# Experts' first layer of a token mixture: 192 features as chunks of 128 and 64 doubled rows in place of two chunks of 96

### What is the reference?

```python
def reference(x, txt, ...):
    h = embed_patches(x, ...)                  # 32 images x 49 patches, 192 features
    h = concatenate([h, txt], axis=1)          # 81 tokens per image
    h = h + attention(layernorm(h), ...)
    x = layernorm(h); x = x + attention2(layernorm1(x), ...)
    t = layernorm2(x).reshape(-1, 192)         # 2592 tokens
    top_val, top_idx = top_k(t @ gate_w.T + gate_b, 2)
    score = softmax(top_val)
    for e in range(8):                         # each token needs two of the eight
        he = gelu(t @ w1[e].T + b1[e])         # 192 -> 768
        ye = he @ w2[e].T + b2[e]              # 768 -> 192
        out = out + cw[:, e:e+1] * ye
    return h + x + out
```

### What does the change do?

The first layer's 192 features are cut into a chunk of 128 and one of 64. The second chunk is doubled to 128 rows, in the weights by the host and in the tokens by a second fetch of features 128 to 191, so that one matmul multiplies the high and the low part of the tokens by the high part of the weights (`x_both`); the matmul for the low part of the weights holds two rows of ones against the bias in high and low part (`x_ones`). Each 128x256 block of the first layer takes five matmuls instead of six. VectorE makes `x_both` with a sign vector (`lower`) and copies 64 rows for `x_ones`. The bias is loaded apart, split at the start of the second block (one instruction on ScalarE, one on VectorE, which waits for it), and put in place by 16 small DMAs. The score and the output row move from the end of a row to its front; consumers count two fetches per tile. The diff is cut to its core.

```diff
@@ -144,11 +152,11 @@
 
 
 
-        w1 = sb("w1", [KC + 1, EXPERTS * W1_SIZE], F16)
+        w1 = sb("w1", [KX, EXPERTS * W1_SIZE], F16)
         w2 = sb("w2", [TILE, EXPERTS * W2_SIZE], F16)
         w1_parts = w1[:, :].rearrange("k (e p c n) -> k e p c n", e=EXPERTS, p=2, c=CHUNKS)
         w2_parts = w2[:, :].rearrange("k (e p c n) -> k e p c n", e=EXPERTS, p=2, c=HIDDEN_CHUNKS)
-        w1_whole = sb("w1_whole", [KC + 1, CHUNKS, HIDDEN])
+        w1_whole = sb("w1_whole", [KX, CHUNKS, HIDDEN])
         w2_whole = sb("w2_whole", [TILE, HIDDEN_CHUNKS, DIM])
 
         with ExitStack() as attention:
...
@@ -225,9 +233,12 @@
 
 
         b2 = sb("b2", [TILE, EXPERTS, DIM])
-        picked = sb("picked", [TILE, SLOTS, SUBS, ROW])
-        x32 = sb("x32", [KC, 2, CHUNKS, WIDE])
-        xs = sb("xs", [KC + 1, 2, 2, CHUNKS, WIDE], F16)
+        picked = sb("picked", [TILE, SLOTS, SUBS, ROW + TOP_K])
+        x32 = sb("x32", [KX, 2, CHUNKS, WIDE])
+        x_hi = sb("x_hi", [KX, 2, CHUNKS, WIDE], F16)
+        x_lo = sb("x_lo", [KX, 2, WIDE], F16)
+        x_both = sb("x_both", [KX, 2, WIDE], F16)
+        x_ones = sb("x_ones", [TOP_K + 2, 2, WIDE], F16)
         h32 = sb("h32", [TILE, 2, THIRDS, PER_THIRD, WIDE])
         hs = sb("hs", [TILE, 2, 2, THIRDS, PER_THIRD, WIDE], F16)
         y = sb("y", [TILE, 2, SUBS, DIM])
...
@@ -460,21 +474,29 @@
             sp.wait_ge(w_lo_ready, 3 * BLOCKS)
 
             def load_expert(e):
-                sp.dma_start(w1_whole[0:KC], t["e1"][e, 0:KC]).then_inc(whole_in, 16)
-                sp.dma_start(w1_whole[KC:KC + 1], t["e1"][e, KC:KC + 1]).then_inc(whole_in, 16)
+                sp.dma_start(w1_whole[:, :, :], t["e1"][e]).then_inc(whole_in, 16)
                 sp.dma_start(w2_whole[:, :, :], t["e2"][e]).then_inc(whole_in, 16)
 
             load_expert(0)
             for name, tile in (("affine", affine), ("gate", w_gate), ("before", before), ("iota", iota),
-                               ("region", region), ("dest", dest), ("padding", padding), ("jota", jota)):
+                               ("region", region), ("dest", dest), ("padding", padding), ("jota", jota),
+                               ("affine_x", affine_x), ("lower", lower), ("b1", b1_in)):
                 sp.dma_start(tile[:], t[name]).then_inc(route_in, 16)
             with sp.Fori(1, EXPERTS) as e:
                 sp.wait_ge(lo_ready, e)
                 load_expert(e)
 
+            sp.wait_ge(lo_ready, EXPERTS)
+            sp.wait_ge(b1_ready, 1)
+            for e in range(EXPERTS):
+                for part in range(2):
+                    row = TOP_K + part
+                    sp.dma_start(w1_parts[row:row + 1, e, 1, 1].rearrange("k (c n) -> k c n", c=BIAS_CUT),
+                                 b1_16[e * BIAS_CUT:(e + 1) * BIAS_CUT, part]).then_inc(b1_in_place, 16)
+
             sp.wait_ge(route_in, 16 * ROUTE_LOADS)
             sp.dma_start(by_two(t["out"][TOKENS:TOKENS + WIDE, :]),
-                         padding[:, :, 0:DIM]).then_inc(out_done, 16)
+                         padding[:, :, META:ROW]).then_inc(out_done, 16)
             for c in range(IMAGES // COMBINE):
                 sp.wait_ge(res_done, (c + 1) * COMBINE)
                 sp.dma_start(t["out"][c * COMBINE * SEQ:(c + 1) * COMBINE * SEQ].rearrange("(b s) d -> s b d", s=SEQ),
...
@@ -498,7 +520,9 @@
 
                 if known is None or known >= SLOTS:
                     sp.wait_ge(ys_out[u], quad * (16 * SUBS))
-                sp.dma_start(picked[:, u], by_two(t["routed"][bass.ds(row[0], WIDE), :])).then_inc(picked_in[u], 16)
+                rows = t["routed"][bass.ds(row[0], WIDE), :]
+                sp.dma_start(picked[:, u, :, 0:ROW], by_two(rows)).then_inc(picked_in[u], 16)
+                sp.dma_start(picked[:, u, :, ROW:], by_two(rows[:, META + KX:ROW])).then_inc(picked_in[u], 16)
 
             tiles(sp, fetch, row_i, (EXPERTS * REGION,))
 
...
@@ -770,13 +794,14 @@
 
             def split(e):
 
-                act.wait_ge(whole_in, e * 48 + 48)
+                act.wait_ge(whole_in, e * 32 + 32)
                 nc.scalar.activation(w1_parts[:, e, 0], w1_whole[:, :, :], ACT.Copy, scale=W_SCALE)
                 nc.scalar.activation(w2_parts[:, e, 0], w2_whole[:, :, :], ACT.Copy, scale=W_SCALE).then_inc(hi_ready, 1)
 
             for b in range(BLOCKS):
                 if b:
                     act.wait_ge(route_in, 16 * ROUTE_LOADS)
+                    nc.scalar.activation(b1_16[:, 0], b1_in[:, :], ACT.Copy, scale=W_SCALE).then_inc(b1_hi_ready, 1)
                     act.wait_ge(norms_ready, 1)
                 normalize(b, 0, 0)
                 pipeline(act, lambda n, p, known: step(b, n, p, known), lag_of(b), None if b else split)
...
@@ -1146,23 +1174,25 @@
                     .then_inc(tables, 1)
 
 
-            for part in range(2):
-                last = nc.vector.memset(xs[KC:KC + 1, :, part, :, :], 1.0 - part).then_inc(xs_ones, 1)
+            nc.vector.memset(x_ones[TOP_K:TOP_K + 2, :, :], 1.0).then_inc(xs_ones, 1)
 
             def rows_in(j, p, known):
 
                 dve.wait_ge(x_ps, j + 1)
                 for c in range(CHUNKS):
-                    last = nc.vector.tensor_scalar(x32[:, p, c], (ps_a, ps_v)[p][0:KC, c * WIDE:(c + 1) * WIDE],
-                                                   affine[:, 1, 0, c:c + 1], affine[:, 1, 1, c:c + 1],
+                    last = nc.vector.tensor_scalar(x32[:, p, c], (ps_a, ps_v)[p][0:KX, c * WIDE:(c + 1) * WIDE],
+                                                   affine_x[:, 0, c:c + 1], affine_x[:, 1, c:c + 1],
                                                    ALU.mult, ALU.add)
                 last.then_inc(x32_ready, 1)
                 if known is None or known >= 2:
                     dve.wait_ge(h_ps, j * THIRDS + (THIRDS - 2 * THIRDS))
                 dve.wait_ge(x32_ready, j + 1)
-                nc.vector.tensor_copy(xs[0:KC, p, 0], x32[:, p]).then_inc(x_hi_ready, 1)
+                nc.vector.tensor_copy(x_hi[:, p], x32[:, p]).then_inc(x_hi_ready, 1)
+                nc.vector.tensor_copy(x_ones[0:TOP_K, p], x32[0:TOP_K, p, 1])
                 dve.wait_ge(x_hi_ready, j + 1)
-                nc.vector.tensor_tensor(xs[0:KC, p, 1], x32[:, p], xs[0:KC, p, 0], ALU.subtract).then_inc(x_ready, 1)
+                nc.vector.tensor_tensor(x_lo[:, p], x32[:, p, 0], x_hi[:, p, 0], ALU.subtract)
+                nc.vector.scalar_tensor_tensor(out=x_both[:, p], in0=x_hi[:, p, 1], scalar=lower[:, 0:1],
+                                               in1=x32[:, p, 1], op0=ALU.mult, op1=ALU.add).then_inc(x_ready, 1)
 
             def hidden_low(j, p, third):
                 dve.wait_ge(h_hi_ready, j * THIRDS + (third + 1))
...
@@ -1389,12 +1419,13 @@
                 p = u % 2
                 if known is None or known >= 2:
                     pe.wait_ge(x32_ready, j - 1)
-                pe.wait_ge(picked_in[u], quad * 16 + 16)
-                for c in range(CHUNKS):
-                    for s in range(SUBS):
-                        at = (c * SUBS + s) * TILE
-                        last = pe.transpose((ps_a, ps_v)[p][0:KC, at:at + TILE],
-                                            picked[:, u, s, c * KC:(c + 1) * KC], ident[:, :])
+                pe.wait_ge(picked_in[u], quad * 32 + 32)
+                for s in range(SUBS):
+                    pe.transpose((ps_a, ps_v)[p][0:KX, s * TILE:(s + 1) * TILE], picked[:, u, s, META:META + KX], ident[:, :])
+                for s in range(SUBS):
+                    at = (SUBS + s) * TILE
+                    last = pe.transpose((ps_a, ps_v)[p][0:KX, at:at + TILE],
+                                        picked[:, u, s, META + KX:], ident[:, :])
                 last.then_inc(x_ps, 1)
 
             def up(j, u, known, first):
...
@@ -1405,12 +1436,13 @@
                         pe.wait_ge(h32_ready, j * THIRDS + (third + 1 - BANKS))
                     bank = hidden_bank(u, third)
                     for m in range(PER_THIRD):
-                        steps = [(w, x, c) for c in range(CHUNKS) for w in range(2) for x in range(2 - w)]
-                        for i, (w, x, c) in enumerate(steps):
-                            k = KC + 1 - c
+                        steps = ((0, 0, x_hi[:, p, 0]), (0, 0, x_lo[:, p]), (1, 0, x_hi[:, p, 0]),
+                                 (0, 1, x_both[:, p]), (1, 1, x_ones[:, p]))
+                        for i, (w, c, x) in enumerate(steps):
+                            k = x.shape[0]
                             at = (w * CHUNKS + c) * HIDDEN + (third * PER_THIRD + m) * 128
                             last = pe.matmul(bank[:, m * WIDE:(m + 1) * WIDE],
-                                             w1[0:k, bass.ds(first + at, 128)], xs[0:k, p, x, c, :],
+                                             w1[0:k, bass.ds(first + at, 128)], x,
                                              start=(i == 0), stop=(i == len(steps) - 1))
```

(48 more changed lines are left out.)

### Where does the old version spend its time?

How to read it: one execution, slowest core, us unless ns; L and a number is a source line. 1 busy time by engine, 2 the same in 40 slices (tenths; PEclk the granted TensorE clock), 3 DMA queues, 4 the chain that set the end, 5 groups by cost and what they waited for, 6 DMA issues and landing times.

```text
span 1060.6 us, 28763 instructions
## 1 busy us (share of the span) xinstructions
PE 863.3 (81%) x10148; PEld 774.3 (73%) x10149; DVE 707.1 (67%) x2286; ACT 468.0 (44%) x918; POOL 454.8 (43%) x801
## 2 busy tenths in 40 slices
PE   7863887788799995687889888888962799999993
PEld 7863776777688885576777777777861699999993
DVE  6494767676766665368887888878875356556561
ACT  1141335343533332445555555555542265555552
POOL 1021543434344335434645656556564043434343
PEclk9985555555555555556555555555555699999997
DMA  8971111211100000000000000001004033333332
GB/s 272 244 182 36 42 59 45 81 53 45 52 0 0 0 1 1 1 2 7 15 28 10 14 28 12 12 10 31 13 11 142 29 50 58 49 55 49 56 51 25
DMA packets 30154, 49.61 MB, mean 47 GB/s; under 512 B 5585, under 2 KB 22548, under 8 KB 30076
## 3 DMA queue, kind: packets, MB, share of 16 engines
q1 hardware_dynamic: 17431, 37.83, 12.7%
q0 software_dynamic: 11136, 9.55, 6.5%
q10 hardware_dynamic: 1541, 1.62, 0.5%
HBM read 34.26 MB, written 13.50 MB: 45 GB/s over the span
## 4 chain that ended last, share of the span: by engine, by line
PE 37%; issue 23%; POOL 20%; DVE 11%; DMA 4%; ACT 2%; SPq 1%; POOLq 1%; DVEq 0%; ACTq 0%
PE ps_s L1412 10%; POOL p_lo L573 10%; PE ps_q L1292 6%; PE ps_q L1427 4%; PE ps_o L1427 3%; POOL routed L634 3%; DVE mpad L1044 2%; PE ps_o L1300 2%; PE ps_v L1307 2%; POOL rstd_s L609 1%; PE ps_a L1336 1%; PE ps_v L1208 1%; POOL stream L618 1%; DVE qm L1063 1%; DMA pixT<-in_pixT 1%
## 5 line engine op out<-in xcount | busy, mean ns | idle before, releaser
L573 POOL TENSOR_TENSOR p_lo<-probs,p_hi 81x243 f16<-81x243 f32 x256 | 164.7, 674 | 183.4 <-ACT probs L738 182.4
L1292 PE MATMUL ps_q<-aT,w_qk 96*128 96x81 f16 x2304 | 169.5, 271 | 40.6 <-DVE aT L987 26.4
L1292 PEld LDWEIGHTS ps_q<-aT,w_qk 96*128 96x128 f16 x2304 | 158.3, 145 | 52.7 <-DVE aT L987 29.8
L1412 PE MATMUL ps_s<-xs,w 97*128 97x256 f16 (+1 forms) x1008 | 121.1, 280 | 6.7 <-DVE xs L1165 4.8
L1412 PEld LDWEIGHTS ps_s<-xs,w 97*128 (+1 forms) x1008 | 99.9, 100 | 23.7 <-issue 8.7
L1351 PE MATMUL ps_q<-values,p_hi 81*81 81x33 f16 x768 | 107.5, 221 | 8.1 <-POOL p_lo L573 4.2
L1351 PEld LDWEIGHTS ps_q<-values,p_hi 81*81 81x81 f16 x768 | 102.8, 169 | 12.6 <-issue 5.3
L1353 PE MATMUL ps_q<-values,p_lo 81*81 81x17 f16 x768 | 105.5, 209 | 0.0
L1353 PEld LDWEIGHTS ps_q<-values,p_lo 81*81 81x81 f16 x768 | 100.3, 171 | 0.0
L1169 DVE TENSOR_TENSOR hs<-h,hs 128x512 f16<-128x512 f32 x84 | 55.4, 685 | 64.4 <-ACT hs L800 64.4
L649 POOL DMA_INDIRECT out<-ys,picked x56 | 87.0, 1553 | 17.9 <-issue 17.7
(11 more groups left out here) (220 smaller groups left out, 1917.5 us busy)
## 6 DMA issues: line engine op xcount, KB each, us to landing
w_whole<-in_e SPq DMA_DIRECT2D x16, 576.0 KB
pixT<-in_pixT SPq DMA_DIRECT2D x16, 392.0 KB, 9.1
pix<-in_pix SPq DMA_DIRECT2D x16, 360.0 KB
picked<-routed SPq DMA_DIRECT2D x28, 194.0 KB, 2.4
w_center<-in_w_center SPq DMA_DIRECT2D x5, 576.0 KB, 6.7
out<-stream SPq DMA_DIRECT2D x4, 486.0 KB
routed<-padding SPq DMA_DIRECT2D x9, 194.0 KB, 5.2
w_qk<-in_qk SPq DMA_DIRECT2D x2, 576.0 KB
```

The source lines that it names most:

```text
L573: last = tt(p_lo[:, p, r], probs[:, r], p_hi[:, p, r], ALU.subtract)
L1292: last = pe.matmul(ps_q[:, (a * GROUPS + g) * SEQ:(a * GROUPS + g + 1) * SEQ], w_qk16[:, block, w, c, a, g, :], aT[:, p, x, c, :], start=( ...
L1412: last = pe.matmul(bank[:, m * WIDE:(m + 1) * WIDE], w1[0:k, bass.ds(first + at, 128)], xs[0:k, p, x, c, :], start=(i == 0), stop=(i == le ...
```

### How long did it take before?

| what | value |
|---|---|
| median of 3 runs | 1064.34 us (1062.1 to 1064.68) |
| profiled execution | 1062.44 us, span 1060.6 us |
| TensorE busy over the span | 863.3 us (81%) |
| VectorE busy | 707.1 us (67%) |
| ScalarE busy | 468.0 us (44%) |
| GpSimd busy | 454.8 us (43%) |
| granted clock, mean | 0.662 |

### Did it help?

The edit hardly moved the run time (+0.35%).

| what | before | after |
|---|---|---|
| median of 16 runs each | 1063.13 us (1059.47 to 1067.72) | 1066.89 us (1063.79 to 1071.32) |
| ratio after/before, 95% interval | | 1.0035 [1.0019, 1.0051] |
| profiled execution, its span | 1062.44 us, 1060.6 us | 1067.35 us, 1065.5 us |
| first fetch of the experts, from the span's start | 820.67 us | 825.08 us |
| from there to the bias of the second tile | 34.1 us | 30.1 us |

The change makes the kernel slower by 3.7 us, with an interval of 2.0 to 5.4 us. The steps are read from VectorE's addition of the bias, once per tile. First the kernel before, then the changed one; in each the second tile's and the 26th's.

A forecast was written before the change was run, and what follows sets the result against it. The prediction took the ring of the four slots, not TensorE, to bound the experts' steps: 11 us more there, about 4 us back at the stage's ends, under 1 us for the bias, about plus 7, giving 1071 us (1059 to 1079).

The forecast's parts named there:

- the ring of the four slots: Experts' stage: transposes, VectorE's preparation, scaling, indirect DMAs and the fetch they release; predicted to limit steps, without TensorE's first layer.
- the five matmuls would give nothing to the steps: Experts' stage: steps held by the ring of the four slots gain nothing from TensorE's shorter first layer.
- the 19 us that TensorE alone would save: Experts' first layer: 30 matmuls instead of 36, 3.43 us instead of 4.12, saving 19 us over 28 tiles.
- 15.1/2, about 7.6 us: Experts' stage before the change: the ring's least time per step, whatever TensorE does, its 15.1 us spread over two steps.
- 5.5 us from transposes to the end of scaling: First piece of the ring: a tile's transposes at 880.56 us, VectorE's preparation, ScalarE's scaling ending at 886.02.
- 9.7 us from there to the transposes that use the freed slot: Second piece of the ring: scaling's end through indirect DMAs and fetch to the next transposes, 1006.47 to 1016.14 us.
- the ring grows by 1.0 us in two steps: Slots' ring: VectorE's longer preparation adds 0.3 us, the second fetch's later landing 0.5 to 1.0; together about 1.0.
- a step grows by 0.5 us, 11 us in 22 steps: Experts' stage: the longer ring adds 0.5 us to each of some 22 steps that it paces, 11 us more.
- the failed step: The claim that the ring kept a step before the change from being shorter than about 7.6 us.
- the start and the end of the stage give back about 4 us: Experts' stage: first tiles at the low clock and the last three, which wait for no slot, save about 4 us.
- the preparation of the bias costs under 1 us: Preparing the first layer's bias apart was predicted to add under 1 us to the kernel's time.
- the 1071 us forecast: Whole kernel after the change: about plus 7 us, range 1059 to 1079; chance of slower by over 0.3% 0.60.

### Why the prediction named the right cause and doubled its size

The main cause of the slower kernel: the change adds a second fetch of each tile's rows and widens the slot for it, and with that the ring of the four slots (transposes, preparation on VectorE, scaling, two indirect DMAs that add the rows into the output, and the fetch that waits for them) became longer than the work of TensorE, which had paced the steps until then. TensorE's busy share fell from 138.25 to 128.65 of 140 us, and the time of the matmuls that were dropped became idle time. Adding the second fetch, with the room for it in the slot, to the kernel before made it slower by 0.46% [0.27%, 0.64%]; leaving it out of the changed kernel, whose second chunk then held other features in operations of the same shapes, gave 1061.72 us instead of 1066.89.

- **That the five matmuls would give nothing to the steps: right.** The prediction set the 19 us that TensorE alone would save against a ring in which the first layer has no place. With the ring opened, by copying the output rows out of the slot and releasing it before the indirect DMAs, the changed kernel took 1052.05 us and the kernel before, with the same edit, 1063.94: the change is worth 11.9 us once the ring no longer holds it back, and the ring kept all of it. The 19 us were too much even for TensorE alone: the usual shortest step went from 7.36 us to about 6.84 us in the changed kernel with early release, 0.52 less, where 19 us in 28 tiles asks for 0.69.
- **That a step before could not be shorter than 15.1/2, about 7.6 us, whatever TensorE does: wrong, and this is the step that failed.** It added 5.5 us from transposes to the end of scaling and 9.7 us from there to the transposes that use the freed slot. The 9.7 us came from a single passage, at 1006.47 to 1016.14 us of the chain of waits, where the fetch was issued 7.31 us after the scaling ended. Over 19 tiles of the kernel before that piece is 5.89 to 6.44 us, 6.17 on the mean; the tile that the prediction took is an exception, with 7.3 to 7.4 us in all six kernels of this study whose fetch waits for the indirect DMAs. With the 2.36 us that a fetch took in the chain, from its issue to the transposes, the ring needs 5.46 + 6.17 + 2.36 = 14.0 us in two steps, 7.0 a step, and TensorE's 7.37 was the limit: 15 of the 24 steps of before took 7.36 or 7.37 us, less than the 7.6 that were called the least. Releasing the slot early in the kernel before changed nothing (ratio 0.9992 [0.9965, 1.0019]). Two rows of the profile of before show a usual passage, a scaling that ends at 870.94 and the fetch it releases 5.95 us later; the transposes at 880.56 us come 3.67 us after that issue:

```profile
870.14 0.80 ACT L809 ACTIVATE ys<-y,picked 128x192 f32<-128x192 f32 x2 [2.98 <-DVE y L1176]
...
876.89 0.33 SPq L501 DMA_DIRECT2D picked<-routed  x1
```

- **That the ring grows by 1.0 us in two steps: about right, a little low.** After the change the pieces are 5.83, 6.22 and 3.29 us on the mean of 19 tiles, 15.3 together, 1.3 us over the 14.0. Of that 0.37 us (0.31 without one long tile) lies between transposes and scaling, where VectorE's operations run 1.0 us instead of 0.69. The other 0.9 lies between the first fetch's issue and the transposes. About half of it goes with the wider slot, in which a single fetch already took 2.85 us to the transposes instead of 2.36, and half with the second issue, which comes 0.72 us later. The indirect DMAs aren't slowed by the added packets: they landed after 3.5 us on the median in both kernels.
- **That a step grows by 0.5 us, 11 us in 22 steps: wrong by the failed step.** The first 0.7 us of growth, from 14.0 to TensorE's 2 x 7.37, went into spare time. A step grew by 0.21 us, 5.0 us in 24 steps. That the steps became longer at all, as forecast, is in part luck: with the ring's true 14.0 us the forecast growth of 1.0 us makes 7.5 us a step, what the steps of before took (7.52), and next to nothing would have been lost. It was the larger growth, 1.3 us, that made the loss.
- **That the start and the end of the stage give back about 4 us: not borne out in that size.** The last two tiles gave 0.87 us. The profiles differ by 4.0 us at the start, but 3.4 of these appeared in the kernel before with early release, which has the same six matmuls and was at a granted clock of 1.00 some 16 to 20 us after its first fetch, where the kernel before was at 0.50. That leaves 0.6 us for the start. Over the eight profiles the stretch from the first fetch to the second tile took 30.7 to 34.1 us with six matmuls and 30.1 to 32.7 with five, so the 0.6 us is well within the scatter.
- **That the preparation of the bias costs under 1 us: not contradicted.** Without it the changed kernel took 1068.96 us (ratio to before 1.0045 [1.0018, 1.0072]).

With these sizes the sum is 5.0 - 0.9 - 0.6 = 3.5 us, beside the measured 3.7; the 1071 us forecast is 6.7 us over the kernel's time as it was then known. The sizes come from single profiles and leave out when the first fetch starts, so the close agreement is partly luck. How much the start of the stage contributes on the mean stays open, since it moves with the clock by more than its share of the sum.

The Trainium skill (Perfetto Trace Analysis, Optimization Strategy) takes a gap that repeats on the engine that should be saturated as a possible sign that there aren't buffers enough for the next tile. The trace agrees for the changed kernel: its waits for a fetch, 6.8 and 2.5 us at TensorE's two transposes in 140 us, went when the slots were released earlier, and TensorE's busy time rose from 128.65 to 138.13 us.

### What carries over to other kernels?

Before a bound engine is relieved, add up the longest ring through its buffers from the usual passages of several tiles, not from the one that the chain of waits happened to cross; the difference between that sum, divided by the steps that it spans, and the engine's own time per step is all that the relief can give, and all that an added transfer may take. A second small transfer in front of a consumer isn't free when the buffer is freed only just in time: here 64 KB beside 194 KB cost a second issue 0.73 us behind the first, and the room for it in the buffer made the first transfer slower by 0.4 us. A buffer held by a slow DMA for a few words of it (here the list of output rows) can be released early by copying these words.

### What did the runs show of the hardware?

- The 64 KB fetch took 2.5 us from issue to landing (median of 18). The 194 KB fetch took 2.4 us before, 2.8 us in the wider slot when it ran alone and 2.7 us when both ran. A third of the bytes saves next to nothing. The Trainium skill (DMA: Bandwidth & Descriptors, Latency and other measured facts) speaks of a fixed cost of a DMA of about 2 us, which the page fits on DMAs issued by GpSimd; the fetches of this trace, issued by SyncE, lie near it with 2.4 and 2.5 us.
- Two fetches issued by SyncE one behind the other in the steps start 0.72 to 0.78 us apart, and an issue takes 0.54 us. In the kernel before, whose fetches are half as many packets, an issue takes 0.33 us, and the first four fetches start 0.52 to 0.55 us apart. So the price of one more issue isn't a fixed one.
- The start of the stage and the attention ahead of it vary between profiles of like code by 3 to 6 us (first fetch at 820.3 to 826.4 us; second tile 30.7 or 34.1 us later), as much as the whole effect; the verdict rests on the 16 runs and on the steps, not on two spans.
